# A four-layer decoder: division at the slot's end, norms that end at their transposes, scores beside weighted values, a later context load, and FFN weights rounded inside a norm

## What was changed

In `narrow_heads` the division of slot t moves from the middle of VectorE's slot t + 1 to the end of its slot t. In `normalize` the eight identity products behind the last transpose go, and hooks are added for work that a caller hands in. In the second layer's cross attention TensorE takes a slot's scores right behind the first turn and the weighted values right behind the scores, then one projection, the second turn and the other projections; VectorE takes maxima and the copy of the weighted values ahead of the projections' copies. In the first feed-forward stage the scales, the rounding and the turning of the weights, and the maximum of the first half of the normed tokens run inside the norm; the second half's maximum stays in the block behind it. The load of the context and of four small vectors moves from ahead of the first barrier into the first norm.

```diff
@@ -272,7 +272,8 @@
                     for i in range(NQ - 3, NQ):
                         evacuated[i % 2].wait(pe, i // 2, 1)
                         logits.rows(i)
-                keep_clock(nc, c, spare, 8)
+                if loads and "late_pe" in loads:
+                    loads["late_pe"](pe)
 
             @block.scalar
             def _(act):
...
                     if stages and g + 1 < len(groups):
                         statistics(g + 1)
+                    if loads and "early_dve" in loads and g == len(groups) - 2:
+                        loads["early_dve"](dve)
                     for i in range(a // W, (a + n) // W):
                         if dstT is not None and i % 2 == 1:
                             evacuate(i)
+                    if loads and "late_dve" in loads and g == len(groups) - 2:
+                        for k in range(2):
+                            evacuated[k].wait(dve, 1, 1)
+                        loads["late_dve"](dve, 4 * W * P)
 
 
 def attention(nc, c, name, cfg, load, before):
...
@@ -1052,15 +1059,13 @@
                 def slot(t, i, g):
                     if has(t, 2):
                         maxima(t + 2, i % 2, 0)
-                    if has(t, -1):
-                        divide(t - 1, 1 - i % 2)
-                    if has(t, 2):
                         maxima(t + 2, i % 2, 1)
                         top_copy(t + 2, i % 2)
                     if has(t, -1):
                         add(t - 1)
                     if i % 2 == 1 and has(t, 1):
                         v_copy(g + 1, 1 - i // 2, t)
+                    divide(t, i % 2)
 
                 def before():
                     v_copy(0, 0, 0)
@@ -1070,7 +1075,6 @@
                         top_copy(t, t)
 
                 def after():
-                    divide(B - 1, 1)
                     add(B - 1)
                 steps(dve, before, slot, after)
 
...
@@ -1623,17 +1627,15 @@
                     two, three = earlier(t, s, u, 2), earlier(t, s, u, 3)
                     if live(two):
                         turn(two[0], two[2], 0)
+                    if has(t, 0):
+                        scores(t, s, u)
+                    if live(three):
+                        weigh(*three)
                     for i in mine[:1]:
                         project(t + 1, 1 - s, i)
-                    if has(t, 0):
-                        scores(t, s, u)
                     if live(two):
                         turn(two[0], two[2], 1)
-                    for i in mine[1:2]:
-                        project(t + 1, 1 - s, i)
-                    if live(three):
-                        weigh(*three)
-                    for i in mine[2:]:
+                    for i in mine[1:]:
                         project(t + 1, 1 - s, i)
                     if u == 3 and has(t, -1):
                         output(t - 1, 1 - s)
...
@@ -1744,17 +1746,17 @@
 
                 def slot(t, s, u):
                     mine = groups[u] if has(t, 1) else ()
-                    one, two, four = (earlier(t, s, u, lag) for lag in (1, 2, 4))
-                    if live(four):
-                        o_copy(*four)
+                    one, two, three = (earlier(t, s, u, lag) for lag in (1, 2, 3))
                     if live(two):
                         copy_turned(two[0], two[2], 0)
                     if live(one):
                         invert(one[0], one[2])
+                    if has(t, 0):
+                        maxima(t, u)
+                    if live(three):
+                        o_copy(*three)
                     for i in mine[:1]:
                         v_copy(t + 1, 1 - s, i)
-                    if has(t, 0):
-                        maxima(t, u)
                     if live(two):
                         copy_turned(two[0], two[2], 1)
                     for i in mine[1:]:
...
             w_ps = [ws.ps(f"w_t{i}", [128, 512]) for i in range(3)]
+
+            def weight_scales(dve):
+                dve.wait_ge(zeroed, 1)
+                dve.wait_ge(b["loaded"], 16 * b["loads"])
+                nc.vector.tensor_reduce(sw[:, 0:6], wn[:, 0:6, :], AX.X, ALU.max, apply_absolute_value=True)
+                nc.vector.tensor_reduce(sw[:, 6:7], wn[:, 6:9, :], AX.XY, ALU.max, apply_absolute_value=True).then_inc(prep, 1)
+                dve.wait_ge(prep, 1)
+                nc.vector.tensor_scalar(sw[:, :], sw[:, :], 1.0 / QMAX, 1e-37, ALU.mult, ALU.max).then_inc(prep, 1)
+                dve.wait_ge(prep, 2)
+                nc.vector.reciprocal(isw[:, :], sw[:, :]).then_inc(prep, 1)
+                dve.wait_ge(prep, 3)
+
+            def whole_weights(dve, seen):
+                for m in range(9):
+                    last = nc.vector.tensor_scalar(wi[:, m, :], wn[:, m, :], isw[:, min(m, 6):min(m, 6) + 1], MAGIC,
+                                                   ALU.mult, ALU.add)
+                last.then_inc(prep, 1)
+                dve.wait_ge(prep, 4)
+                nc.vector.tensor_scalar(wi[:, :, :], wi[:, :, :], MAGIC, None, ALU.subtract).then_inc(prep, 1)
+                nc.vector.tensor_scalar(diag[:, :], c["ident"][:, :], sw[:, 6:7], None, ALU.mult).then_inc(diag_made, 1)
+                nc.vector.tensor_reduce(mx[:, 1:2], c["nT"][:, 0:seen], AX.X, ALU.max, apply_absolute_value=True) \
+                    .then_inc(half_max, 1)
+
+            def turn_weights(pe):
+                pe.wait_ge(prep, 5)
+                for m in range(9):
+                    last = nc.tensor.transpose(w_ps[m // 4][:, (m % 4) * 128:(m % 4) * 128 + 128], wi[:, m, :],
+                                               c["ident"][:, :])
+                last.then_inc(turned, 1)
+                pe.wait_ge(diag_made, 1)
+                nc.tensor.matmul(w_ps[2][:, 256:384], c["ones"][:, :], diag[:, :], start=True, stop=True).then_inc(turned, 1)
+
+            start_loads(sc, dict(prepare_pool=fill, dma=dma, early_dve=weight_scales, late_dve=whole_weights,
+                                 late_pe=turn_weights), before)
             with nc.Block() as block:
                 @block.gpsimd
                 def _(pool):
                     pool.wait_ge(scaled, 1)
-                    nc.gpsimd.partition_all_reduce(amax[:, 0:1], mx[:, 0:1], 128, REDUCE_MAX) \
-                        .then_inc(all_max, 1)
+                    nc.gpsimd.partition_all_reduce(amax[:, 0:1], mx[:, 0:1], 128, REDUCE_MAX).then_inc(all_max, 1)
 
                 @block.scalar
                 def _(act):
                     act.wait_ge(b["loaded"], 16 * b["loads"])
                     nc.scalar.activation(clip[:, :], clip[:, :], ACT.Sigmoid).then_inc(clipped, 1)
 
-                @block.tensor
-                def _(pe):
-                    pe.wait_ge(prep, 5)
-                    for m in range(9):
-                        last = nc.tensor.transpose(w_ps[m // 4][:, (m % 4) * 128:(m % 4) * 128 + 128], wi[:, m, :],
-                                                   c["ident"][:, :])
-                    last.then_inc(turned, 1)
-                    pe.wait_ge(diag_made, 1)
-                    nc.tensor.matmul(w_ps[2][:, 256:384], c["ones"][:, :], diag[:, :], start=True, stop=True) \
-                        .then_inc(turned, 1)
-
                 @block.vector
                 def _(dve):
-                    dve.wait_ge(zeroed, 1)
-                    nc.vector.tensor_reduce(mx[:, 0:1], c["nT"][:, :], AX.X, ALU.max, apply_absolute_value=True) \
-                        .then_inc(scaled, 1)
-                    dve.wait_ge(b["loaded"], 16 * b["loads"])
-                    count = [0]
+                    dve.wait_ge(half_max, 1)
+                    nc.vector.tensor_reduce(mx[:, 2:3], c["nT"][:, B * 64:B * 128], AX.X, ALU.max,
+                                            apply_absolute_value=True).then_inc(half_max, 1)
+                    dve.wait_ge(half_max, 2)
+                    nc.vector.tensor_reduce(mx[:, 0:1], mx[:, 1:3], AX.X, ALU.max).then_inc(scaled, 1)
+                    count = [5]
 
                     def then(ins):
                         count[0] += 1
                         ins.then_inc(prep, 1)
...
@@ -4318,6 +4329,15 @@
         def inputs(sp):
 
             sp.dma_start(c["x"][:, :, :], T["x"].rearrange("b s d -> s b d")).then_inc(x_in, 16)
+
+        def l0_norm(loads):
+            def dma(sp):
+                loads["dma"](sp)
+                context(sp)
+            normalize(nc, c, "n0a", c["x"], 128, c["nT"], ["ln"], loads=dict(loads, dma=dma))
+
+        def context(sp):
+
             sp.dma_start(c["ctx"][:, :, :], T["ctx_1024"].rearrange("b s d -> s b d")).then_inc(context_in, 16)
             for i, n in enumerate(names):
                 sp.dma_start(c["norm_wb"][:, i:i + 1], column(T[n]), allow_slow_non_contiguous=True) \
@@ -4345,7 +4365,7 @@
             normalize(nc, c, "n2c", c["ctx"], SC, c["cT"], [])
 
         stages = [
```

(14 more changed lines are left out.)

## The program it belongs to

```python
x = x + _L0_attn_ref(_layernorm(x), ...)          # 16 heads of 8, softmax over 128 keys
x = x + _L0_xattn_ref(_layernorm(x), ctx_1024, ...)
x = x + _L0_ffn_ref(_layernorm(x), ...)           # weights and activations rounded to 8 bits
...
x = x + _L1_xattn_ref(ctx_1024, _layernorm(x), ...)   # 16 heads of 64 over 128 + 77 keys
...
x = x + _L3_xattn_ref(ctx_1024, ctx_1024, _layernorm(x), ...)   # 16 heads of 8 over 77 keys
...
def _weight_fake_quant(w):
    scale = jnp.max(jnp.abs(w), axis=1, keepdims=True) / QMAX
    return jnp.clip(_ste_round(w / scale), -QMAX - 1.0, QMAX) * scale
def _act_fake_quant(x, clip_factor):
    scale = jax.nn.sigmoid(clip_factor) * jnp.max(jnp.abs(x)) / QMAX
    return jnp.clip(_ste_round(x / scale), -QMAX - 1.0, QMAX) * scale
```

## Where the time went without the edit

| | |
|---|---|
| time, median of 3 runs | 3007.36 us |
| profiled execution | 3010.11 us, span 3008.3 us, mean granted clock 0.918 |
| PE, PEld busy | 2572.3 us (86%), 2086.9 us (69%) |
| DVE, ACT, POOL busy | 1720.4 us (57%), 1275.1 us (42%), 1010.9 us (34%) |
| DMA moved from 0 to 17 us | 197 GB/s; the engines' first vector work on x at 18.09 us |
| first attention, 41 to 301 us | PE busy 229.05, PEld 171.68, DVE 141.06; granted clock 0.95 |
| second layer's cross attention, 700 to 1255 us | PE busy 552.18, PEld 414.80, DVE 341.50; granted clock 1.00 |
| VectorE's first wide operation of the feed-forward stage | 497.25 us; the first rounding of tokens at 512.18 us |

### One profiled run, no edit

One profiled execution on the slowest core, in us unless ns is written; L12 is line 12 of the kernel. 1 busy time (PEld: TensorE's weight loads), 2 busy tenths in 40 slices (PEclk: granted clock), 3 DMA queues, 4 the chain that ended last, 5 costly groups with the idle time before them and its releaser, 6 DMA issues. The chain is left out here.

```text
span 3008.3 us, 73991 instructions
## 1 busy us (share of the span) xinstructions
PE 2572.3 (86%) x25429; PEld 2086.9 (69%) x25429; DVE 1720.4 (57%) x4320; ACT 1275.1 (42%) x3972; POOL 1010.9 (34%) x1278
## 2 busy tenths in 40 slices
PE   5998896488999999999655799989986997996796
PEld 3776784276777777777655777777875876776685
DVE  2555586855666666666565556655344984554334
ACT  2443344454444444443324355542542653432353
POOL 2000443333232323222234334435542542011744
PEclk8999997599999999999788999989996998997898
DMA  2000000002000000000200000012420000001332
GB/s 51 2 0 1 13 0 8 4 29 81 0 0 0 0 0 0 0 0 0 59 1 5 22 1 1 1 48 83 117 70 20 1 1 4 1 0 43 119 102 83
DMA packets 108176, 73.21 MB, mean 24 GB/s; under 512 B 19087, under 2 KB 101232, under 8 KB 107731
## 3 DMA queue, kind: packets, MB, share of 16 engines
q1 hardware_dynamic: 99795, 53.96, 6.5%
q0 software_dynamic: 8192, 16.79, 1.8%
HBM read 42.15 MB, written 28.57 MB: 24 GB/s over the span
## 5 line engine op out<-in xcount | busy, mean ns | idle before, releaser
L1511 POOL TENSOR_TENSOR l_xattn_probs<-l_xattn_probs,l_xattn_rsum 128x820 f32<-128x820 f32 x128 | 198.7, 1552 | 509.5 <-DVE l_xattn_rsum L1718 509.5
L1673 ACT ACTIVATE l_xattn_probs<-l_xattn_scores,l_xattn_neg_max 128x205 f32<-128x205 f32 x512 | 214.2, 430 | 169.6 <-DVE l_xattn_neg_max L1711 169.6
L1726 DVE COPY l_xattn_probs_t<-l_xattn_pt 103x512 f32<-103x512 f32 x256 | 175.4, 685 | 64.5 <-PE l_xattn_pt L1597 64.5
L2703 DVE TENSOR_TENSOR l_ffn_hidden<-l_ffn_silu,l_ffn_up 128x256 f32<-128x256 f32 x184 | 77.5, 421 | 185.8 <-ACT l_ffn_silu L2531 176.1
L1597 PE MATMUL l_xattn_pt<-ident,l_xattn_probs 128*103 128x128 f32 x1024 | 167.1, 286 | 4.5 <-DVE l_xattn_probs_t L1726 2.9
L1597 PEld LDWEIGHTS l_xattn_pt<-ident,l_xattn_probs 128*103 128x103 f32 x1024 | 127.2, 169 | 43.6 <-issue 43.4
L2531 ACT ACTIVATE l_ffn_silu<-l_ffn_gate 128x256 f32<-128x256 f32 x184 | 70.5, 383 | 196.9 <-PE l_ffn_up L2442 196.8
L2343 POOL DMA_INDIRECT mix_in<-l_ffn_tokens,l_ffn_row_of x128 | 123.2, 963 | 86.0 <-DVE l_ffn_row_of L2610 48.8
L1711 DVE TENSOR_REDUCE l_xattn_neg_max<-l_xattn_scores 128x4 f32<-128x820 f32 x128 | 129.2, 1009 | 38.7 <-PE l_xattn_scores L1583 38.4
L1614 PEld LDWEIGHTS l_xattn_o<-l_xattn_probs_t,l_xattn_v 103*64 103x64 f32 x2048 | 109.2, 136 | 60.3 <-issue 55.8
L1614 PE MATMUL l_xattn_o<-l_xattn_probs_t,l_xattn_v 103*64 103x128 f32 x2048 | 140.1, 279 | 0.7 <-DVE l_xattn_heads_out_t L1734 0.7
(11 more groups left out here) (738 smaller groups left out, 7212.6 us busy)
## 6 DMA issues: line engine op xcount, KB each, us to landing
mix_out<-l_ffn_sorted SPq DMA_DIRECT2D x20, 512.0 KB, 3.2
l_ffn_sorted<-mix_in SPq DMA_DIRECT2D x12, 512.0 KB, 5.7
mix_in<-zeros SPq DMA_DIRECT2D x10, 512.0 KB, 4.8
l_ffn_sorted<-mix_in SPq DMA_DIRECT2D x8, 448.0 KB, 6.4
mix_in<-l_ffn_tokens,l_ffn_row_of POOLq DMA_INDIRECT x128, 2.2
l_ffn_sorted<-mix_in SPq DMA_DIRECT2D x8, 256.0 KB, 2.9
mix_out<-l_ffn_sorted SPq DMA_DIRECT2D x8, 192.0 KB, 2.1
out<-x_tokens SPq DMA_DIRECT2D x2, 640.0 KB, 4.3
```

The source lines that it names most:

```text
L1511: nc.gpsimd.tensor_tensor(P[:, u, :, 0:NK], P[:, u, :, 0:NK], rsum[:, u, :].unsqueeze(2).to_broadcast([128, 4, NK]), ALU.mult) \
L1673: last = nc.scalar.activation(P[:, u, hh, 0:NK], S_ps[:, u % 2, eo, jj * NK:(jj + 1) * NK], ACT.Exp, bias=nmax[:, u % 2, eo, jj:jj + 1], a ...
L1726: nc.vector.tensor_copy(PT[:, u % 2, pair, :], PT_ps[0:KH, :]).then_inc(turned_copied.sem, 1)
```

## Timing with the edit

New time over old: 0.9856, so faster.

The changed kernel takes 2964.73 us, the median of 4 runs (2960.18 to 2966.66), against 3007.9 us (3004.16 to 3009.61) on the same chip: a ratio of 0.9856 with a 95% interval of 0.9841 to 0.9871, 43 us less. The profiled execution took 2960.18 us, 50 us less than that of before (3010.11 us), so stage lengths from these two traces add up to somewhat more than the medians show.

A forecast was written before the change was run, and what follows sets the result against it. TensorE was taken to bound the loops, and the slowest engine ahead of the barrier the stage borders. Terms of 16 + 19 + 11 + 6 + 5 = 57 us, cut to 50, gave 2957 us, range 2930 to 2988.

The forecast's parts named there:

- the two terms for the attention loops: Second layer's cross attention, 16 us, and the division's move in the first and last cross attention loops, 19 us.
- The 7 us kept back for waits that reappear: Whole kernel: the terms sum to 57 us, but some waits reappear elsewhere, so only 50 us was forecast.
- Norms: About 14 norms: identity products end 1 us behind the last evacuation; 14 us, less 3 for the clock: 11 us.
- The allowance of 3 us for the clock: Norms without identity products: 3 of 14 us left for a clock that falls sooner.
- Narrow heads: First and last cross attention: TensorE's 0.32 us waits for the division go, about 10 us and 9 us.
- hidden under the scores: First and last cross attention: the division at the slot's end costs TensorE no wait; about 10 us and 9 us.
- Wide heads: Second cross attention: one of four 0.25 us pauses dropped in 128 slots, up to 32 us, half taken back: 16 us.
- Feed-forward weights: Feed-forward stage: of 15 us some 6.5 remain, while the norm gets about 2.5 longer: 6 us less.
- Start: Kernel start: x alone, 2.1 MB at 197 GB/s, lands near 12.5 us, not work starting at 18.09: 5 us.
- The slower side: Second cross attention: late turned copies cost each of 128 slots 0.7 us, 90 us against 41 gained: 3056 us; slower 0.06.

## Looking back

### Why the prediction was right, and which terms were mis-sized

The largest part of the 43 us, nearly half, is the removal of eight identity products behind the last transpose of each norm. Taking out these products alone, with nothing else changed, gave 2985.94 us against 3004.76 us on the same chip, a ratio of 0.993 [0.9913, 0.9946]; putting them back into the changed kernel cost 17 us by the ratios, 21.6 us between the profiled spans. The forecast (2957 us, between 2930 and 2988) held the measured 2964.73 us, but partly by luck: the two terms for the attention loops, 35 us together, came out at about 13, and the one for the norms, 11 us, at 17 to 21. The 7 us kept back for waits that reappear were a round sum and no reading.

- **Norms: forecast 11 us, measured 17 to 21.** The step was read from one norm, that of the first feed-forward stage, where the products end 1.06 us behind the last evacuation, and taken for all of about 14, less 3 us for the clock. There are 15. In ten it held: from the first statistics to the first work behind the barrier they were 0.9 to 1.5 us longer with the products. It failed for four norms, where the evacuation is over well before the products end: the three that end in the router's products (3.2, 3.6 and 3.6 us) and one of the context (2.4 us), 12.8 us together. There all or most of the eight products, 16 instructions, stood alone ahead of the barrier; behind the router's products they ran at the 1.2 GHz level (granted clock 0.50) and took 3.76 us in place of 1.95. The allowance of 3 us for the clock was found in one stage: it gained nothing in five of six traces, with a granted clock of 0.79 in a stretch that had 1.00 with the products, and in another stage the clock rose some 7 us sooner without the products. The Trainium skill, page "TensorE: Matmul & The Clock Gate", section "What's actually happening", says that the clock is set by how busy TensorE has been recently. The busy time that the profile shows does not bear this out here: TensorE was busy 6.06 of 8 us in that stretch with the clock at 1.00 and at 0.79 alike, and 9.00 of 9 us at 0.50 at the end of a norm with a router. Why the run with the narrow heads' division put back, also without the products, kept 1.00 in the same stretch stays open.
- **Narrow heads: forecast 19 us, measured 8 by times, 8 to 9 by the length of the two loops.** The mechanism was right: TensorE's waits for the division before the weighted values fell from 30 (10.9 us) to one (2.1 us) in the first attention and from 31 (14.6 us) to two (2.4 us) in the last cross attention. But the division is 1.24 us of VectorE wherever it stands. At the slot's end it delays the next slot's first maxima, for which the second half of the scores waits: in the first attention 7.5 us in 14 slots where it was 3.1 us in 2. The step that failed is "hidden under the scores". The loop of the first attention gained 3 to 4 us in place of 10, that of the last cross attention 5 in place of 9. In the second loop the new wait is only 2.7 us, so where the rest of its 12.2 us went was not found.
- **Wide heads: forecast 16 us (32 won, 16 lost), measured 5 (753.1 to 748.1 us for the stage).** The pauses of the weight loads that the profile marks fell from four in a slot (three of 0.25 us, one of 0.17 us) to two (0.25 and 0.17 us). Three of a tile's four slots gained only 0.17 to 0.19 us each, about 18 us over 32 tiles and not 32. By the Trainium skill, page "TensorEngine Tiling (Array Packing)", section "Key Properties", changing the tiling mode drains TensorE. This trace agrees only in part, with 0.25 us between scores and turn before the change, but none that the profile marks between turn and scores after it (0.14 us). The loss was foreseen in kind: the second turned copy holds the next slot's first turn, and TensorE's waits for turned copies grew from 2.9 us in 4 slots to 14.2 us in 35. It was charged evenly over the slots and is in the third of a tile's four, which went from 4.95 to 5.31 us. VectorE's order is only part of the cause. With that copy moved ahead of the projection copy the third slot took 5.15 us, still with a wait for it, and the fourth lost more, since its output product then waited 0.75 us for the projection copies, so that the kernel became 22 us slower by the ratios. With the maxima moved ahead of the inverse the third slot stayed at 5.30 us. What is left is TensorE's list: behind the third slot's second turn one projection stands before the next first turn, and there is one bank for the turns. In the run with the copy moved, the turn ends at 1001.50 us, the copy takes from 1001.67 to 1002.36 us, and the next turn comes at 1002.51 us, 0.16 us after that projection was done. In the old order the weighted values, 0.85 us of weight loads, stood in that gap too. This last step is read from the traces and not shown by a run; none put them back there with the rest of the new order kept.
- **Feed-forward weights: forecast 6 us, measured 5.3** (35.2 to 29.9 us from the norm's first statistics to the first rounding of tokens; the trace alone, no run undid it). These 5.3 us are not quite free of the norms' part: with the products alone gone the stage had already shrunk by 1.0 us. The norm grew as expected. What was not in the sum is that the reduction over partitions on GpSimd, formerly hidden under the weights' work, is waited for by VectorE for 2.2 us.
- **Start: forecast 5 us, measured 4.8** (18.09 to 13.30 us). Dividing x's bytes by the rate of the mixed load, 197 GB/s, put the landing near 12.5 us. In the kernel after 161 GB/s moved in the first 13 us, and the work began 0.8 us later than that; the gain had been rounded down to 5 us, so this does not show in it.

Added up by what undoing each part cost, or by the trace where none undid it: 17 for the norms, 7 for the wide heads, 8 for the narrow heads, 5.3 and 4.8, 42 us of the 43 measured. Each of the first three is a difference of two ratios whose intervals reach 5 us to either side, so the close sum is partly chance, but there is no sign that the parts help or hinder each other. The slower side, a turned copy late in every slot, did not come: it was late in one slot of four.

### What to carry to other kernels

Work that only keeps a clock up costs its full length where it stands last ahead of a barrier, so look at what else is still running there, norm by norm and not from one example: a tail without cover, at the lower clock, cost more than three times the usual. When a busy engine's step is moved to where it hides, follow it to the step it now pushes. With one buffer between two engines, count the work that stands between its fill and its next fill before taking some of that work away.

### What the runs showed of the hardware

Eight 128-wide float32 identity products took 1.95 us in the ordinary norm and 3.76 us in a stretch with a granted clock of 0.50, in which TensorE was shown busy 9.00 of 9.00 us. Weight loads paused 0.25 us between the 64-row scores and the 64-column weighted values although both are small shapes, and 0.17 us on the way back to full ones, while 0.14 us, not marked as idle, lay between full-shape turns and scores. The marked pauses of a slot fell from 0.92 to 0.42 us, and the slot gained 0.17 to 0.19 us. VectorE waited 2.22 us for a reduction over partitions on GpSimd whose own row is 0.38 us long.
